# A mixture of experts with its shared expert made for four tiles at a time, and probabilities stored beside the token rows

## The chip, the cores and the metric

One core of a Trainium2 chip (trn2) runs the whole program. The metric is device time in microseconds, the median of several runs; one further execution was taken with the hardware profiler.

## What is computed

Two layers over x of 8 x 256 rows of 512: attention with 16 heads, then a feed-forward part, twice. The change lies in the first feed-forward part, a mixture of 64 experts with a shared expert, over T = 2048 normalised rows `xf`:

```python
scores = jax.nn.softmax(xf @ gate_w.T, axis=-1)          # E = 64
topk_w, topk_idx = jax.lax.top_k(scores, K)              # K = 6
# every expert takes its first CAP = 128 tokens in order, the others are dropped
gx = xp[buf_tok]                                         # xp has a row of zeros at T
gu = jnp.einsum('ech,ehi->eci', gx, gate_up_proj)        # I = 192
g, u = jnp.split(gu, 2, axis=-1)
eo = jnp.einsum('eci,eih->ech', jax.nn.silu(g) * u, down_proj) * buf_w[..., None]
routed = jnp.zeros((T + 1, h), x.dtype).at[buf_tok.reshape(-1)].add(eo.reshape(-1, h))[:T]
shared = jax.nn.silu(xf @ shared_gate_w.T) * (xf @ shared_up_w.T) @ shared_down_w.T   # SI = 384
return (routed + shared).reshape(b, s, h)
```

All matmuls of it are in 32-bit floats, save those that count positions, which are in bf16.

## The kernel before

The program has four blocks: attention `a0`, the mixture `m0` (`mixture`, L1019), attention `a1`, and a last part `m1`. X, 16 tiles of 128 rows (`TILES`), stays in SBUF. In each block every engine has its own list of instructions, in an order written out by hand, and engines meet through semaphores only. SyncE (SP) and ScalarE issue plain DMAs, GpSimd (POOL) the indirect ones.

**Tile stage** (L1184, L1279, L1357; before, each tile by itself). VectorE normalises tile t into `xl` (L1349), SP stores it to the DRAM tensor `token_rows` (L1145), TensorE transposes it (`turn`, L1171), ScalarE copies it to `xT` (L1277). TensorE makes the logits (L1191), then the shared expert's gate and up products, `wide[0]` and `wide[1]`, each as 3 x 4 calls of 128 columns (L1202); a call with 32-bit operands shows as two instructions. Then it transposes tile t+1, multiplies the hidden values of tile t-1 by the down weights (`shared_down`, L1180), and last the choices by triangular ones and by ones (L1213, L1214), which gives every choice its position at its expert (`place`). VectorE takes the maximum of the logits, the probabilities, the best six (`max`, `match_replace`), and, once `place` is there, keeps the choices below 128 and makes for each of the six a slot number in `index` and a weight (21 steps, `ROUTE_OPS`); it also multiplies the hidden values and adds the shared result to X (L1355). ScalarE's exponentials and silus use different tables, so a table load of its own stands in the trace beside them. POOL scatters, six indirect DMAs a tile, pairs of (token, weight) into the DRAM tensor `table` at the slot number (L1472).

**Hand-over.** SP waits for all 96 scatters and loads the table to `tokens` (L1149). POOL gathers for every expert its 128 token rows of 2048 B into one of four `gx` buffers (L1480). TensorE starts on experts when all tiles are done.

**Expert stage.** For expert e TensorE makes 3 x 4 calls on gathered, transposed rows (L1251), transposes those of e+1 (L1230), and makes the down product of e-1 (L1239, L1240). VectorE multiplies that by the tokens' weights from `tokens` into `eo` (L1423), and ScalarE issues its store (L1323). Expert weights, 1.15 MB in three DMAs (L1127 to L1129), have eight buffers (`RING`); SP loads those of e+8 once the down product of e is made. The first eight loads stand ahead of everything else that SP does but the shared weights. POOL's gather of e waits until TensorE has transposed e-4 (`gx_turned`). After the block, `a1` begins by collecting the rows of experts through `index`.

Of the kernel before, what the change touches and what calls it, by code (L numbers as in the profile page):

```python
# [5 lines left out]
F32 = mybir.dt.float32  # L6
# [36 lines left out]
REST = I_N - 128  # L43
T_N = TILES * 128
# [32 lines left out]
class Loaded:  # L77
# [4 lines left out]
    def __init__(self, nc, ctx, X, mem, x):  # L82
        self.X, self.mem, self.x = X, mem, x
        self.x_in = [ctx.enter_context(nc.semaphore(f"x_in{n}")) for n in range(B // 2)]
# [4 lines left out]
    def on_sync(self, sp, batches):  # L89
        for b in batches:  # L90
            sp.dma_start(self.X[:, CT * b:CT * (b + 1), :], self.x[b].rearrange("(t p) n -> p t n", p=128))\
              .then_inc(self.x_in[b // 2], 16)

    def stats_on_vector(self, dve, i):
        dve.wait_ge(self.x_in[i // (2 * CT)], 32)
# [923 lines left out]
def mixture(nc, d, X, mem):  # L1019
# [4 lines left out]
    table = nc.dram_tensor("table", [SLOTS, 2], I32, kind="Internal").ap()  # L1024
    token_rows = nc.dram_tensor("token_rows", [T_N + 1, N], F32, kind="Internal").ap()
    with ExitStack() as ctx:
# [16 lines left out]
        xT = [sb(f"xT{p}", [128, KT, 128], F32) for p in range(2)]  # L1043
        silu = sb("silu", [128, SI], F32)
        hid = [sb(f"hid{p}", [128, SI], F32) for p in range(2)]
        before = sb("before", [128, 128], BF16)
        ones = sb("ones", [128, 128], BF16)
        first_slot = sb("first_slot", [128, E_N], F32)
        first_slot_i = sb("first_slot_i", [128, E_N], I32)
# [4 lines left out]
        pp = sb("pp", [128, E_N + 8], F32)  # L1054
# [4 lines left out]
        kept = sb("kept", [128, E_N], F32)  # L1059
        weight = sb("weight", [128, E_N], F32)  # L1060
        slot = sb("slot", [128, E_N], F32)
        slots8 = sb("slots8", [128, 8], F32)
        dropped = sb("dropped", [128, 8], F32)
        matches = sb("matches", [128, TOP, E_N], F32)
        empty = sb("empty", [128, E_N, 2], I32)
        nought = sb("nought", [1, N], F32)
        choices = sb("choices", [128, TILES, TOP, 2], I32)
        tokens = sb("tokens", [128, E_N, 2], I32)
        gx = [sb(f"gx{r}", [128, N], F32) for r in range(GATHERED)]
# [7 lines left out]
        wide = [pb(f"wide{p}", [128, N], F32) for p in range(2)]  # L1077

        logits, place = (pb(n, [128, N], F32)[:, 0:E_N] for n in ("logits", "place"))
        down = [pb(f"down{p}", [128, N], F32) for p in range(2)]  # L1080

# [5 lines left out]
        wide_made, silu_set, hid_set = sem("wide_made"), sem("silu_set"), sem("hid_set")  # L1087
        chosen_set, place_made, place_read = sem("chosen_set"), sem("place_made"), sem("place_read")
        down_made, added = sem("down_made"), sem("added")
        index_set = sem("index_set")  # L1090
        xl_stored = [sem(f"xl_stored{n}") for n in range(AHEAD)]
        table_clear, scattered, tokens_in = (sem(n) for n in ("table_clear", "scattered", "tokens_in"))
# [15 lines left out]
        def over_tiles(eng, tile):  # L1108

            for t in range(AHEAD):  # L1110
                tile(t, t)
# [707 lines left out]
```

## Time and profile before

| | us |
|---|---|
| runs | 1777.05, 1772.97, 1776.61 (median 1776.61) |
| profiled execution | 1774.07 (span 1772.3) |
| TensorE busy | 1677.9 |
| VectorE, ScalarE, GpSimd busy | 1064.3, 857.2, 749.1 |
| mixture: first instruction to last expert's store issued | about 540 to 1042 |

Times in rows are microseconds from the start of the span unless a view says ns. PE is TensorE, PEld its weight loads, DVE VectorE, ACT ScalarE, POOL GpSimd, SP SyncE; SPq and ACTq mark DMA issues. A row of the instructions in order of time gives start, duration, engine, line of the kernel, operation, what it writes and reads, and in brackets how long the engine was idle before it and who released it.

### The profile page before, as it was taken

What the parts mean: (1) busy time and instruction counts of PE and PEld (TensorE: products, weight loads), DVE (VectorE), ACT (ScalarE), POOL (GpSimd) and SP (SyncE); (2) the same over time, 40 slices, a digit from 0 to 9 for tenths busy, and PEclk for the clock granted to TensorE, in tenths of its full rate; (3) what the DMA queues carried; (4) which work ended last, traced back from release to release, by engine and by line L of the source; (5) the groups of instructions that cost most, each with busy time, mean ns of one, the idle gap of its engine ahead of it and who ended that gap; (6) DMA issues with size and microseconds to landing.
All of it is one profiled execution on the core that took longest, in us unless ns stands there. A gap on an engine that the chain in (4) does not pass through costs nothing. (4 is left out here: it accounts for less than half of the span.)

```text
span 1772.3 us, 28220 instructions
## 1 busy us (share of the span) xinstructions
PE 1677.9 (95%) x9240; PEld 890.2 (50%) x9240; DVE 1064.3 (60%) x2324; ACT 857.2 (48%) x1650; POOL 749.1 (42%) x673
## 2 busy tenths in 40 slices
PE   9899999999996999699999978899999999997998
PEld 6333333333335887588888853333333333336664
DVE  5987888778815777122222248687888787813221
ACT  1376767677642433122222210467766767643443
POOL 5747565766001766311111137867666643000000
PEclk9899999999998999799999988899999999998999
DMA  8454555444218100499999957888778845214000
GB/s 200 79 104 93 113 111 98 96 99 97 68 44 283 38 28 22 144 350 351 349 353 349 321 165 161 155 147 162 143 162 149 151 94 97 68 44 155 0 0 12
DMA packets 123010, 250.59 MB, mean 141 GB/s; under 512 B 24723, under 2 KB 26131, under 8 KB 122517
## 3 DMA queue, kind: packets, MB, share of 16 engines
q1 hardware_dynamic: 92724, 189.61, 40.6%
q0 software_dynamic: 20480, 42.04, 11.6%
q10 hardware_dynamic: 9696, 17.57, 2.8%
q8 instruction: 58, 0.95, 0.2%
q14 instruction: 52, 0.42, 0.1%
HBM read 155.15 MB, written 42.64 MB: 112 GB/s over the span
## 5 line engine op out<-in xcount | busy, mean ns | idle before, releaser
L794 DVE TENSOR_REDUCE a1mx<-a1sc 128x1 f32<-128x512 f32 x512 | 331.0, 683 | 93.1 <-PE a1sc L552 92.4
L794 DVE TENSOR_REDUCE a0mx<-a0sc 128x1 f32<-128x512 f32 x512 | 327.6, 684 | 81.3 <-PE a0sc L552 80.8
L738 ACT ACTIVATE a0probs<-a0st 128x512 f32<-128x512 f32 x512 | 277.6, 594 | 149.3 <-PE a0st L573 147.0
L738 ACT ACTIVATE a1probs<-a1st 128x512 f32<-128x512 f32 x512 | 277.6, 594 | 147.1 <-PE a1st L573 144.1
L1251 PEld LDWEIGHTS m0wide<-m0gxT,m0w 128*128 128x128 f32 x1536 | 183.1, 193 | 31.8 <-issue 31.6
L1251 PE MATMUL m0wide<-m0gxT,m0w 128*128 128x128 f32 x1536 | 183.7, 277 | 1.7 <-ACT m0gxT L1304 1.7
L1480 POOL DMA_INDIRECT m0gx<-token_rows,m0tokens x64 | 60.7, 949 | 237.0 <-PE m0tp L1230 225.9
L587 PE MATMUL a1o_ps<-a1probs,a1vz 128*32 128x512 f32 x1024 | 137.3, 609 | 0.2 <-ACT a1probs L738 0.2
L587 PE MATMUL a0o_ps<-a0probs,a0vz 128*32 128x512 f32 x1024 | 137.2, 608 | 0.2 <-ACT a0probs L738 0.2
L573 PE MATMUL a1st<-a1qst,a1kst 49*128 49x512 f32 x512 | 130.2, 502 | 7.1 <-DMA a1qst<-a1mrow 7.0
L573 PEld LDWEIGHTS a1st<-a1qst,a1kst 49*128 49x128 f32 x512 | 48.6, 184 | 173.4 <-ACT a1probs L738 131.3
L573 PE MATMUL a0st<-a0qst,a0kst 49*128 49x512 f32 x512 | 129.8, 500 | 4.6 <-DMA a0qst<-a0mrow 4.6
L573 PEld LDWEIGHTS a0st<-a0qst,a0kst 49*128 49x128 f32 x512 | 48.5, 184 | 170.5 <-ACT a0probs L738 131.2
L130 POOL DMA_INDIRECT X<-expert_rows,index x72 | 113.7, 1580 | 47.0 <-DMA X<-expert_rows,index 27.6
L1311 ACT ACTIVATE m0sg<-m0wide 128x128 f32<-128x128 f32 x64 | 17.8, 278 | 236.9 <-PE m0wide L1251 236.9
L1472 POOL DMA_INDIRECT table<-m0choices,index x96 | 94.6, 986 | 77.4 <-issue 59.8
L552 PE MATMUL a1sc<-a1kst,a1qst 48*128 48x512 f32 x512 | 121.3, 424 | 5.4 <-DVE a1mx L794 4.0
L552 PE MATMUL a0sc<-a0kst,a0qst 48*128 48x512 f32 x512 | 121.1, 420 | 4.0 <-DVE a0mx L794 1.7
L1431 DVE TENSOR_TENSOR m0hx<-m0wide,m0sg 128x128 f32<-128x128 f32 x64 | 18.7, 292 | 170.7 <-ACT m0sg L1312 170.7
L1423 DVE TENSOR_SCALAR m0eo<-m0down,m0tokens 128x512 f32<-128x512 f32 x64 | 48.0, 751 | 74.7 <-PE m0down L1240 68.8
L940 POOL TENSOR_TENSOR a0shuf<-a0shuf,a0sin_t 128x512 f32<-128x512 f32 x30 | 38.4, 1279 | 114.4 <-DVE a0shuf L786 114.4
L552 PEld LDWEIGHTS a1sc<-a1kst,a1qst 48*128 48x128 f32 x512 | 60.8, 188 | 28.0 <-DVE a1mx L794 13.5
(255 smaller groups left out, 2686.5 us busy)
## 6 DMA issues: line engine op xcount, KB each, us to landing
m0w<-in_gate_up SPq DMA_DIRECT2D x64, 768.0 KB, 6.2
m0w<-in_down SPq DMA_DIRECT2D x64, 256.0 KB, 6.8
expert_rows<-m0eo ACTq DMA_DIRECT2D x64, 256.0 KB, 7.1
a0kst<-a0halves SPq DMA_DIRECT2D x96, 128.0 KB, 4.2
a1kst<-a1halves SPq DMA_DIRECT2D x96, 128.0 KB
a0qst<-a0halves SPq DMA_DIRECT2D x93, 128.0 KB, 4.5
a1qst<-a1halves SPq DMA_DIRECT2D x93, 128.0 KB, 5.5
a0scr_u<-a0u SPq DMA_DIRECT2D x32, 256.0 KB
```

The source lines that it names most:

```text
L130: pool.indirect_dma_start(out=self.X[:, CT * b + t, :], out_offset=None, in_=self.mem["expert_rows"], in_offset=self.offset(CT * b + t, k) ...
L552: pe.matmul(sc[:, sc_use[gs, 2 * pair + e] % BANKS, :], qst[p][at:at + SCORE_K, i, 128 * nt:128 * (nt + 1)], kst[p][at:at + SCORE_K, i, :] ...
L573: pe.matmul(st[:, (n + e) % BANKS, :], kst[p][at:at + SHIFT_K, i, 128 * mt:128 * (mt + 1)], qst[p][at:at + SHIFT_K, i, :], start=True, sto ...
L587: mm = pe.matmul(o_ps[32 * j:32 * (j + 1), :], vz[b % 2][:, mt, QUAD * quad + j, :], probs[g % PROBS][:, j, :], start=(mt == 0), stop=(mt ...
L738: nc.scalar.activation(probs[g % PROBS][:, 2 * pair + e, :], st[:, n % BANKS, :], ACT.Exp, scale=scale).then_inc(exp_set, 1)
L794: dve.tensor_reduce(mx[q % 2][:, col:col + 1], sc[:, sc_use[gs, j] % BANKS, :], AX.X, ALU.max, negate=True).then_inc(max_set, 1)
L940: pool.tensor_tensor(sh, sh, sin_t[:], ALU.mult).then_inc(pool_chain, 1)
L1251: mm = pe.matmul(wide[p][:, 128 * m:128 * (m + 1)], w1[r][:, k, 128 * m:128 * (m + 1)], gxT[p][:, k, :], start=(k == 0), stop=(k == KT - 1))
L1423: dve.tensor_scalar(eo[p][:], down[p][:], weight_of, None, ALU.mult).then_inc(eo_set, 1)
L1431: dve.tensor_tensor(hx[p][:, 0, :], wide[p][:, 128:256], sg[:, 0, :], ALU.mult)
L1472: pool.indirect_dma_start(out=table, out_offset=bass.IndirectOffsetOnAxis(index[:, t, k:k + 1].bitcast(U32), 0), in_=choices[:, t, k, :], ...
L1480: pool.indirect_dma_start(out=gx[e % GATHERED][:], out_offset=None, in_=token_rows, in_offset=bass.IndirectOffsetOnAxis(tokens[:, e, 0:1]. ...
```

## The change

Tiles form four groups of four. The shared expert's first products take all 512 columns of a group in one call, and the work of a group is cut into pieces: six up pieces (gate and up product for each third of the hidden values, 4 calls each) and four down pieces (one tile each). TensorE walks through the tiles with logits, transposes of tile t+4, a piece, places, a piece; eight of the 40 pieces remain behind the last tile. `up` has three PSUM banks, `hid` one buffer for a group; logits and places share a bank. The first four tiles are normalised ahead, and 16 matmuls on `ident` stand ahead of the first transposes.

`token_rows` is 64 columns wider: SP stores a tile's 64 probabilities beside its rows, the table keeps only token numbers (written by the scatters from `names`), and every gather brings rows of 576 values, of which value 512 + e is the weight for expert e. VectorE needs 9 steps for a tile in place of 21; positions over the capacity are cut with one minimum. A `gx` buffer now serves until the weights have been used, so a gather waits for `eo_set` too. SP issues the first eight expert loads one by one behind the tiles' stores, POOL clears the unused parts of buffers between its scatters, ScalarE loads the table of exponentials ahead of its use, and loops of SP, VectorE and the tiles are written out. The loads of x are waited for in two semaphores instead of four.

```diff
+ROW = N + E_N
+FAR = 1 << 20
+GROUP = 4
+PARTS = SI // 128
...
-            for r in range(RING):
-                load_expert(r, r)
             sp.wait_ge(consts_set, CONSTS)
-            sp.dma_start(table.rearrange("(c e) j -> c e j", e=E_N), empty[:]).then_inc(table_clear, 16)
-            sp.dma_start(token_rows[T_N:T_N + 1, :], nought[:]).then_inc(table_clear, 16)
-            sp.dma_start(expert_rows[SLOTS:SLOTS + 1, :], nought[:]).then_inc(table_clear, 16)
-            def rows_of(tensor, t):
-                return tensor[128 * t:128 * (t + 1), :] if isinstance(t, int) else tensor[bass.ds(128 * t, 128), :]
-            def tile(kt, t):
-                n = kt % AHEAD
+            sp.dma_start(table.rearrange("(c e) j -> c (e j)", e=E_N), empty[:]).then_inc(table_moved, 16)
+            sp.dma_start(token_rows[T_N:T_N + 1, :], nought[:]).then_inc(table_moved, 16)
+            sp.dma_start(expert_rows[SLOTS:SLOTS + 1, :], nought[:, 0:N]).then_inc(table_moved, 16)
+            def store_row(t):
                 sp.wait_ge(xl_set, t + 1)
                 own(sp)
-                sp.dma_start(rows_of(token_rows, t), xl[n][:]).then_inc(xl_stored[n], 16)
-            over_tiles(sp, tile)
+                sp.dma_start(token_rows[128 * t:128 * (t + 1), 0:N], xl[t % AHEAD][:])\
+                  .then_inc(xl_stored[t % AHEAD], 16)
+            for t in range(AHEAD):
+                store_row(t)
+            for t in range(TILES):
+                sp.wait_ge(rows_set, t + 1)
+                own(sp)
+                sp.dma_start(token_rows[128 * t:128 * (t + 1), N:ROW], pp[t % 2][:, 0:E_N])\
+                  .then_inc(pp_stored[t % 2], 16)
+                if t + AHEAD < TILES:
+                    store_row(t + AHEAD)
+                if t < RING:
+                    load_expert(t, t)
...
+        PIECES = [("up", 0, n) for n in range(2 * PARTS)]
+        for g in range(1, TILES // GROUP):
+            PIECES += [("up", g, 0), ("down", g - 1, 0), ("down", g - 1, 1),
+                       ("up", g, 1), ("down", g - 1, 2), ("down", g - 1, 3)]
+            PIECES += [("up", g, n) for n in range(2, 2 * PARTS)]
+        PIECES += [("down", TILES // GROUP - 1, j) for j in range(GROUP)]
...
+            def logits_of(t):
+                g, at = t // GROUP, 128 * (t % GROUP)
                 pe.wait_ge(xT_set, t + 1)
-                if kt > 0:
+                if t > 0:
                     pe.wait_ge(ex_set, t)
+                    pe.wait_ge(place_read, t)
...
+            def shared_up(g, n):
+                m, use = n // 2, 2 * PARTS * g + n
+                if g == 0 and n == 1:
+                    pe.wait_ge(weights_in[1], 32)
+                if n == 0:
+                    pe.wait_ge(xT_set, GROUP * (g + 1))
+                if use >= len(up):
+                    pe.wait_ge(silu_set if n % 2 else hid_set, (use - len(up)) // 2 + 1)
+                for k in range(KT):
+                    mm = pe.matmul(up[use % len(up)][:], (sg_w, su_w)[n % 2][:, k, 128 * m:128 * (m + 1)],
+                                   xT[g % 2][:, k, :], start=(k == 0), stop=(k == KT - 1))
+                mm.then_inc(up_made, 1)
+            def shared_down(g, j):
+                t = GROUP * g + j
+                pe.wait_ge(hid_set, PARTS * (g + 1))
+                if t >= 2:
+                    pe.wait_ge(added, t - 1)
+                for m in range(PARTS):
+                    mm = pe.matmul(down[t % 2][:], hid[:, m, 128 * j:128 * (j + 1)], sd_w[:, m, :],
+                                   start=(m == 0), stop=(m == PARTS - 1))
+                mm.then_inc(down_made, 1)
+            def piece(i):
+                kind, g, n = PIECES[i]
+                (shared_up if kind == "up" else shared_down)(g, n)
...
+            for _ in range(16):
+                pe.matmul(route[:, 0:128], ident[:], ident[:], start=True, stop=True)
+            for t in range(AHEAD):
+                turn(t)
             pe.wait_ge(weights_in[0], 32)
             pe.wait_ge(consts_set, CONSTS)
-            over_tiles(pe, tile)
-            shared_down(TILES - 1, TILES - 1, 1)
+            for t in range(TILES):
+                logits_of(t)
+                if t + AHEAD < TILES:
+                    turn(t + AHEAD)
+                piece(2 * t)
+                places_of(t)
+                piece(2 * t + 1)
+            for i in range(2 * TILES, len(PIECES)):
+                piece(i)
...
+            pe.wait_ge(consts_set, CLEARED_RESTS)
+            pe.wait_ge(hid_set, PARTS * TILES // GROUP)
+            pe.wait_ge(added, TILES)
...
+            def table_of_exponentials(n):
+                nc.scalar.activation(warm[:, n:n + 1], ident[:, 0:1], ACT.Exp)
+            for t in range(AHEAD):
+                turned_out(t)
+            table_of_exponentials(TILES)
+            for t in range(TILES):
                 act.wait_ge(nmax_set, t + 1)
-                nc.scalar.activation(ex[:], logits, ACT.Exp, bias=nmax[:], accum_out=total[:])\
-                  .then_inc(ex_set, 1)
-                act.wait_ge(wide_made, 2 * t + 1)
-                if kt > 0:
-                    act.wait_ge(hid_set, t)
-                nc.scalar.activation(silu[:], wide[0][:, 0:SI], ACT.Silu).then_inc(silu_set, 1)
-                if kt < TILES - 1:
-                    if kt > 0:
-                        act.wait_ge(wide_made, 2 * t)
-                    turned_out(t + 1, 1 - p)
-            turned_out(0, 0)
-            over_tiles(act, tile)
+                nc.scalar.activation(ex[:], logits, ACT.Exp, bias=nmax[:], accum_out=total[:]).then_inc(ex_set, 1)
+                if t + AHEAD < TILES:
+                    turned_out(t + AHEAD)
+                if t > 0:
+                    piece_out(2 * t - 1)
+                piece_out(2 * t)
+                table_of_exponentials(t)
+            for i in range(2 * TILES - 1, len(PIECES)):
+                piece_out(i)
...
+            def piece_out(i):
+                kind, g, n = PIECES[i]
+                if kind == "down":
+                    t = GROUP * g + n
+                    dve.wait_ge(down_made, t + 1)
+                    dve.tensor_tensor(X[:, t, :], down[t % 2][:], X[:, t, :], ALU.add).then_inc(added, 1)
+                elif n % 2:
+                    use = PARTS * g + n // 2
+                    dve.wait_ge(silu_set, use + 1)
+                    dve.wait_ge(up_made, 2 * use + 2)
+                    if g > 0:
+                        dve.wait_ge(down_made, GROUP * g)
+                    dve.tensor_tensor(hid[:, n // 2, :], up[(2 * use + 1) % len(up)][:], silu[use % 2][:], ALU.mult)\
+                       .then_inc(hid_set, 1)
...
-                for k in range(TOP):
-                    chain(dve.scalar_tensor_tensor(matches[:, k, :], slot[:], slots8[:, k:k + 1], weight[:],
-                                                   ALU.is_equal, ALU.mult))
-                dve.tensor_reduce(choices_f[:, t, :, 1], matches[:], AX.X, ALU.add).then_inc(index_set, 1)
+                dve.tensor_scalar(index[:, t, :], slots8[:], -1.0, float(SLOTS), ALU.add, ALU.min)\
+                   .then_inc(index_set, 1)
                 assert chain.n == ROUTE_OPS, chain.n
-            chain(dve.memset(pp[:, E_N:E_N + 8], -1.0))
+                piece_out(2 * t)
...
+            def expert_out(e):
+                p = e % 2
                 dve.wait_ge(out_made, e + 1)
-                if ke >= 2:
-                    dve.wait_ge(eo_stored[p], 16 // 2 * (e - p))
-                weight_of = tokens_f[:, e, 1:2] if isinstance(e, int) else tokens_f[:, bass.ds(e, 1), 1]
-                dve.tensor_scalar(eo[p][:], down[p][:], weight_of, None, ALU.mult).then_inc(eo_set, 1)
-            def expert(e, ke, p):
+                if e >= 2:
+                    dve.wait_ge(eo_stored[p], 16 * (e // 2))
+                dve.tensor_scalar(eo[p][:], down[p][:], gx[e % GATHERED][:, N + e:N + e + 1], None, ALU.mult)\
+                   .then_inc(eo_set, 1)
...
             def gather(e):
                 if e >= GATHERED:
                     pool.wait_ge(gx_turned, e - GATHERED + 1)
                     own(pool)
+                    pool.wait_ge(eo_set, e - GATHERED + 1)
+                    own(pool)
                 pool.indirect_dma_start(out=gx[e % GATHERED][:], out_offset=None, in_=token_rows,
-                                        in_offset=bass.IndirectOffsetOnAxis(tokens[:, e, 0:1].bitcast(U32), 0))\
+                                        in_offset=bass.IndirectOffsetOnAxis(tokens[:, e:e + 1].bitcast(U32), 0))\
                     .then_inc(gx_in[e % GATHERED], 16)
```

Left out: declarations of buffers and semaphores, `turn`, `places_of`, the first steps of the choice, ScalarE's `piece_out` (the silu of every even up piece), constants, and the semaphores of x.

## Rows read from the trace of the kernel before

**Rows 1.** The page, part 1: engine, busy us (share of the span) xinstructions

```profile
PE 1677.9 (95%) x9240; PEld 890.2 (50%) x9240; DVE 1064.3 (60%) x2324; ACT 857.2 (48%) x1650; POOL 749.1 (42%) x673
```

**Rows 2.** Busy us by stretches, then granted clock, DMA share, GB/s

```profile
650.00:700.00 50.00, 50.00 (x364) 41.84 (x363) 38.83 (x148) 19.69 (x30) 30.75 (x32) 1.00 0.09 28
...
710.00:720.00 10.00, 0.00 (x0) 0.00 (x0) 0.00 (x0) 0.00 (x0) 5.86 (x6) 0.50 0.04 7
...
880.00:930.00 50.00, 50.00 (x334) 40.44 (x333) 13.36 (x30) 11.33 (x30) 9.47 (x10) 1.00 1.01 354
```

**Rows 3.** Instructions in order of time, first tile: start, duration, engine, line

```profile
550.93 1.94 PE L1191 MATMUL m0logits<-m0gate_w,m0xT 128*128 128x64 f32 x8 [0.77 <-ACT m0xT L1277]
...
552.91 0.22 DVE L1362 TENSOR_REDUCE m0nmax<-m0logits 128x1 f32<-128x64 f32 x1 [3.92 <-PE m0logits L1191]
...
553.05 0.54 DVE L1349 TENSOR_SCALAR m0xl<-X,m0moment,m0rstd 128x512 f32<-128x512 f32 x1
```

**Rows 4.** Instructions in order of time, a steady tile

```profile
672.31 0.54 DVE L1349 TENSOR_SCALAR m0xl<-X,m0moment,m0rstd 128x512 f32<-128x512 f32 x1
...
672.90 0.66 PE L1171 MATMUL m0tp<-ident,m0xl 128*128 128x128 f32 x4
...
673.39 2.74 PE L1180 MATMUL m0down<-m0sd_w,m0hid 128*128 128x512 f32 x6
...
674.57 0.19 DVE L1378 TENSOR_TENSOR m0so_far<-m0so_far,m0chosen 128x64 bf16<-128x64 bf16 x1
...
676.03 1.08 PE L1191 MATMUL m0logits<-m0gate_w,m0xT 128*128 128x64 f32 x8
...
676.95 2.90 PE L1202 MATMUL m0wide<-m0xT,m0sg_w 128*128 128x128 f32 x24
...
679.68 2.84 PE L1202 MATMUL m0wide<-m0xT,m0su_w 128*128 128x128 f32 x24
```

**Rows 5.** Instructions in order of time, last tile to first expert

```profile
703.81 2.82 PE L1180 MATMUL m0down<-m0sd_w,m0hid 128*128 128x512 f32 x6
...
708.64 0.55 DVE L1405 TENSOR_REDUCE m0choices<-m0matches 128x6 f32<-128x384 f32 x1
...
710.05 0.98 POOL L1472 DMA_INDIRECT table<-m0choices,index  x1 [1.51 <-DVE m0choices L1405]
...
716.46 0.98 POOL L1472 DMA_INDIRECT table<-m0choices,index  x1 [0.31 <-issue]
...
718.60 0.33 SPq L1149 DMA_DIRECT2D m0tokens<-table  x1
...
720.65 1.00 POOL L1480 DMA_INDIRECT m0gx<-token_rows,m0tokens  x1 [3.21 <-DMA m0tokens<-table]
...
726.08 4.64 PE L1251 MATMUL m0wide<-m0gxT,m0w 128*128 128x128 f32 x24 [0.77 <-ACT m0gxT L1304]
```

**Rows 6.** Instructions in order of time, one period of the expert stage

```profile
880.99 0.56 PEld L1230 LDWEIGHTS m0tp<-ident,m0gx 128*128 128x128 f32 x4
...
883.73 0.75 DVE L1423 TENSOR_SCALAR m0eo<-m0down,m0tokens 128x512 f32<-128x512 f32 x1 [1.22 <-PE m0down L1240]
...
884.24 0.39 SPq L1128 DMA_DIRECT2D m0w<-in_down  x1
...
885.87 0.56 PEld L1230 LDWEIGHTS m0tp<-ident,m0gx 128*128 128x128 f32 x4
```

**Rows 7.** DMA issues, 760:1020 us: KB each, median us to landing

```profile
m0w<-in_gate_up SPq DMA_DIRECT2D x51, 768.0 KB, 6.2
...
m0w<-in_down SPq DMA_DIRECT2D x51, 256.0 KB, 6.7
...
m0gx<-token_rows,m0tokens POOLq DMA_INDIRECT x53, 6.6
```

**Rows 8.** DMA issues around two single gathers, at 792.28 and at 720.65

```profile
m0gx<-token_rows,m0tokens POOLq DMA_INDIRECT x1, 6.7
...
m0gx<-token_rows,m0tokens POOLq DMA_INDIRECT x1, 3.4
```

More of the change, by code:

```diff
@@ L83, in __init__ @@
         self.X, self.mem, self.x = X, mem, x
[L84 removed]
+        self.x_in = [ctx.enter_context(nc.semaphore(f"x_in{n}")) for n in range(2)]
     def run_of(self, b):
@@ L1058, in mixture @@
         so_far = [sb(f"so_far{p}", [128, E_N], BF16) for p in range(2)]
-        kept = sb("kept", [128, E_N], F32)
-        weight = sb("weight", [128, E_N], F32)
+        first_slot = sb("first_slot", [128, E_N], F32)
         slot = sb("slot", [128, E_N], F32)
         slots8 = sb("slots8", [128, 8], F32)
[L1063 to L1069, printed above, removed]
+        empty = sb("empty", [128, E_N], I32)
+        nought = sb("nought", [1, ROW], F32)
+        names = sb("names", [128, TILES], I32)
+        tokens = sb("tokens", [128, E_N], I32)
+        gx = [sb(f"gx{r}", [128, ROW], F32) for r in range(GATHERED)]
         gxT = [sb(f"gxT{p}", [128, KT, 128], F32) for p in range(2)]
@@ L1076, in mixture @@
         tp = [pb(f"tp{p}", [128, KT, 128], F32) for p in range(2)]
-        wide = [pb(f"wide{p}", [128, N], F32) for p in range(2)]
-        logits, place = (pb(n, [128, N], F32)[:, 0:E_N] for n in ("logits", "place"))
+        up = [pb(f"up{n}", [128, N], F32) for n in range(3)]
+        route = pb("route", [128, N], F32)
+        logits, place = route[:, 0:E_N], route[:, E_N:2 * E_N]
         down = [pb(f"down{p}", [128, N], F32) for p in range(2)]
+        wide = up[0:2]
         weights_in = [sem(f"weights_in{n}") for n in range(2)]
@@ L1172, in turn @@
                 mm.then_inc(turned, 1)
-            def shared_down(t, kt, p):
-                pe.wait_ge(hid_set, t + 1)
-                if kt >= 1:
-                    pe.wait_ge(added, t)
-                for k in range(SI // 128):
-                    mm = pe.matmul(down[p][:], hid[p][:, 128 * k:128 * (k + 1)], sd_w[:, k, :],
-                                   start=(k == 0), stop=(k == SI // 128 - 1))
-                mm.then_inc(down_made, 1)
-            def tile(kt, t):
-                p = kt % 2
+            def logits_of(t):
+                g, at = t // GROUP, 128 * (t % GROUP)
@@ L1434, in expert @@
                    .then_inc(hx_set, 1)
-                if ke > 0:
-                    expert_out(e - 1, ke - 1, 1 - p)
-            dve.wait_ge(tokens_in, 16)
-            for e in range(3):
-                expert(e, e, e % 2)
-            with dve.Fori(1, E_N // 2 - 1) as i:
-                for p in range(2):
-                    expert(2 * i + 1 + p, 3 + p, 1 - p)
-            expert(E_N - 1, E_N - 1, 1)
-            expert_out(E_N - 1, E_N - 1, 1)
+                if e > 0:
+                    expert_out(e - 1)
```

194 lines of the change are left out of this document (91 added, 103 removed).

## Prediction

> **What bounds the kernel now.** I read the page first, for which engine is full, then the busy time by stretches, then the instructions in order of time at three places: the first tile, a steady tile, and the hand-over from routing to the experts. TensorE is busy 1677.9 of 1772.3 us [rows 1], so a gain must either take work off TensorE or fill one of its holes. The stretches show how the mixture runs: full through the tiles, an idle hole of over ten microseconds with the clock down at half (0.50, that is 1.2 GHz), then full again through the 64 experts with the DMA queues at a share of 1.01 and 354 GB/s [rows 2]. So the tile stage is bound by TensorE, the hole by a chain of scatters and transfers, and the expert stage by TensorE with the DMAs as near to their own bound as can be read. Whatever the change does outside the mixture is small, and I treat three places: tile stage, hole, expert stage.
>
> **Tile stage: the matmuls.** Before, TensorE in a steady tile spends 0.49 us on the transposes (672.90 to 673.39), 2.58 on the shared down projection (673.39 to 676.03 less two short place matmuls, six instructions of 512 columns, so 0.43 each), 0.92 on the logits (676.03 to 676.95) and 2.73 us for each half of the shared up projection (676.95 to 679.68, 24 instructions of 128 columns, 0.114 each) [rows 4]. A tile is 9.6 us. After, an "up" piece is 4 calls, 8 instructions of 512 columns: 8 x 0.43 = 3.44 us. There are 24 up pieces, 82.6 us, against 32 x 2.73 = 87.4 before: 4.8 us less. The 16 down pieces stay 2.58 each, 41.3 us.
>
> **Tile stage: new waits on TensorE.** The transposes of tile t+4 now stand directly behind the logits of tile t, and their input is written by VectorE only after it has taken the maximum of those very logits. First tile before: logits end at 550.93 + 1.94 = 552.87, the maximum starts at 552.91, the normalised tile at 553.05 takes 0.54 [rows 3]; TensorE picks it up 0.05 later (672.31 + 0.54 = 672.85, then 672.90 [rows 4]). That is 0.77 us in which TensorE has only waiting instructions, where before two halves of the up projection stood in between. It happens in 12 tiles. The positions to the queue, `places_of`, wait for the choice, which is ready 2.7 us after the logits (674.57 + 0.19, counted from 672.31 - 0.14, when the maximum starts [rows 3, 4]); the turn and one piece cover this. Three one-off waits come on top. Piece 6 needs the copy of tile 7's transposes, made just before: 1.0 us. In tiles 5 and 10 VectorE must write the first part of `hid` of a new group, waits for the fourth down piece of the old one (2t+1 in the list), and only then frees `place`, for which the next logits wait: a pass over 128x512 is 0.75 us [rows 6], plus slot arithmetic and two hand-overs, 1.3 us each time. Ahead of the last four down pieces nothing covers the last product: 1.0 us.
>
> **Tile stage: the sum.** The statistics are the same; the first transposes come at 548.6 instead of 549.05, as three small VectorE instructions now follow the normalising. Four transposes and copies through two buffers end near 551.5, then logits 0.92, the wait 0.77 and turn 4 at 0.49 give 553.6 with some slack for the first piece. From there: 82.6 + 41.3 + 15 logits x 0.92 = 13.8, 11 turns x 0.49 = 5.4, 11 waits x 0.8 = 8.8, 16 pairs of place matmuls at an exposed 0.1 = 1.6, and 1.0 + 2.6 + 1.0, in all 158.1 us: the shared expert ends at 711.7. Before, it ended at 703.81 + 2.82 = 706.6 [rows 5]. So the stage gets about 5 us longer, although its matmuls get cheaper. This already takes the warm clock: before, the first logits ran 1.94 us [rows 3] against 0.92 warm. The 16 warm-up matmuls, 32 instructions at 4.64 / 24 = 0.19 us each cold [rows 5], take some 6 us from 540 and end before 548.6, so they delay nothing. If they don't warm it, 2.5 us come back.
>
> **The hole.** Before, after the last tile's choices (708.64 + 0.55) come 0.86 us to POOL, six scatters at 1.28 us (710.05 to 716.46), the last one landing, the load of the table at 718.60, the gather at 720.65, and the first expert's gate matmuls at 726.08, cold: 4.64 us where 2.90 is the warm price of such a group [rows 4, 5]. After, eight pieces lie behind tile 15's places and one in them: logits of tile 15 end near 683.6, index at about 691 (VectorE waits for piece 31 first), six scatters to 699, table load at 701.0, first gather at 703, landed near 706.5. The shared expert ends at 711.7, so the chain is hidden with 5 us to spare. What is left is the last addition, which TensorE waits for (`added`), 1.0 us, and transposes and copy, 1.5 us: first expert at 714.2, and warm. Gain: 726.08 - 714.2 = 11.9, plus 4.64 - 2.90 = 1.7, together 13.6 us. If the piece order costs twice as many waits as I count, 9; if the turn's wait is hidden after all, up to 17. POOL is not the bound: 7.7 us of scatters and up to 0.5 of a cleared rest per tile against some 8.5 us a tile, in all 128 us, which counted from the first choices at some 555 ends at 683, before the last index.
>
> **Expert stage: where it may be given back.** TensorE repeats every 4.88 us (880.99 to 885.87 [rows 6]) and is never idle [rows 2]. The weight of a token now lies in the gathered row, so a buffer is free only when `eo` has been multiplied, and POOL's gather e waits for `eo_set` of e-4; behind it in POOL stand only later gathers, and for it waits the transposing of expert e on TensorE. Before it waited for the transposes of e-4, 4 periods ahead. Now: transposes of expert a+2 start at 880.99, `eo` of expert a ends at 883.73 + 0.75 = 884.48, POOL reacts after 0.86 (709.19 to 710.05 [rows 5]): issue at 885.34. The transposes of a+4 are due at 880.99 + 2 x 4.88 = 890.75. So 5.4 us are left for a landing, where 4 periods less a little were left before. In general, with L from issue to landing, the period is P = (4.35 + L) / 2 when L is above 5.4.
>
> What is L? Idle queues give 3.4, the loaded stage gives 6.6 in the middle [rows 7, 8]. But the gather will be issued 2.8 us later in the cycle than before, behind the three weight loads. One gather of before was late by chance, issued at 792.28, 2.4 us behind its rhythm: 6.7 [rows 8]. That is the upper row: P = 5.53, 0.65 us per expert. The lower: if the gather lands with the first load of its cycle, nothing is lost. Between them I take that it lands with the second load, issued 884.24, landing after 6.7, that is 890.9 [rows 6, 7]: L = 5.6, and 0.1 for the longer rows, since a longer period also leaves the queues some idle time. P = 5.02, 0.14 more. It holds while weights are reloaded, for about 54 experts: 7.6 us. Bounds: 0 and 0.65 x 54 = 35. The bytes say much the same: now 350 GB/s x 4.88 us = 1.71 MB per expert; 128 rows of 256 bytes more are 0.033 MB, so 4.97 us at the same 350 GB/s.
>
> The Trainium skill, "DMA: Bandwidth & Descriptors" (SWDGE vs HWDGE vs iDMA, and Queues), has packets of at most 4096 B and engines that change between queues at packets. By that, two rows of 2048 B fit a packet and only one of 2304 B, so the gather would need twice the turns; this speaks against the change, and is the last rival below. In the part on bandwidth it puts the HBM limit of a core near 358 GB/s, by which 1.74 MB would take an estimated 4.86 us and the bytes alone would cost nothing; the trace's 354 GB/s agrees with such a limit and doesn't decide it.
>
> **Rest.** The probabilities' stores (128 x 256 B a tile) and expert loads moved behind them in SP's queue: the first load is now issued near 556 and the eighth near 620, wanted from 714 on; tokens' rows now leave earlier. SP's later work, the table load, is behind none of them by then. Taken at nothing; with the cover gone, a load costs its 6.2 us. Nine VectorE steps in place of 21 free about 3 us of VectorE a tile, which was not the bound. The changed waiting for x is met long before: nothing.
>
> **Sum.** The profiled execution took 1774.07 us (span 1772.3). 1774.07 - 13.6 + 7.6 = 1768.1. The median of the runs shown is 2.5 us above the profiled one: 1770.6.
>
> **Rivals.** (1) The gather lands in time, expert stage unchanged: 1776.6 - 13.6 = 1763. For it: the idle time that a longer period leaves, and 3.4 on idle queues [rows 8]; against: 6.6 in the loaded stage [rows 7]. (2) The gather loop binds and the gain is given back: with L = 6.7, +35 - 13.6 gives 1798; with L = 6.2, P = 5.28 and 1785. It decides from P = 5.13 (13.6 / 54 = 0.25), L = 5.9. For it: the row at 792.28. This is the slower side. (3) The tile stage loses more than I count, as one order on TensorE now ties ScalarE, VectorE and itself together: 9 us or less of gain, with 7.6 given back 1775, the same as now; this is also the case in which routing doesn't run ahead. (4) The packet rule: the waiting part of the landing, 6.6 - 3.4 = 3.2, grows by half before the queues run dry: L = 8.2, P = 6.3, +76: 1840.
>
> **How the numbers follow.** My forecast case (P from 4.95 to 5.08, 1766 to 1774) 0.34, rival 1 0.24, rival 2 0.26 (two thirds of it below 1790), rival 3 0.13, rival 4 0.03. A measurement of this kernel tells about 0.3%, 5.3 us. Faster by more: rival 1 and over half of the forecast case, 0.43; within: the rest of it, rival 3, a little of rival 2, 0.29; slower 0.28. The range runs from the largest tile gain with no loss (1776.6 - 17 = 1759) to the smallest with P near 5.35 (1776.6 - 9 + 24 = 1791).
>
> **What would show it.** The first gate matmuls of the experts near 714 at full clock; POOL's gathers waiting for `eo` instead of the transposes; a wait of TensorE's transposes for the DMA of `gx`, and a period of 5.0 in the middle of the stage; 0.8 us of idle behind the logits in twelve tiles. A period of 4.88 makes rival 1 right, above 5.13 rival 2. A first expert after 718 makes the tile sum wrong.

## The result and the profile after

| | before | after |
|---|---|---|
| median of the runs, us | 1776.5 (beside after) | 1819.2 (1813.9 to 1822.9) |
| ratio, 95% interval | | 1.0242 [1.0214, 1.0271] |
| profiled execution (span) | 1774.07 (1772.3) | 1813.94 (1812.2) |
| first expert's gate matmuls begin | 726.08 | 716.06 |
| last `eo` begins | 1040.76 | 1078.32 |

The kernel is 43 us slower. I had forecast 1770.6 us, in a range of 1759 to 1791; the time lies above all of it. The table shows where it went: the experts begin 10 us earlier, as planned, but from their first gate matmuls to the last `eo` they take 362.3 us instead of 314.7.

The page of the kernel after, first line of part 1 (to be read beside [rows 1]) and two rows of part 5:

```profile
PE 1692.1 (93%) x8696; PEld 845.7 (47%) x8696; DVE 1008.2 (56%) x2129; ACT 847.8 (47%) x1653; POOL 749.7 (41%) x672
...
L1512 POOL DMA_INDIRECT m0gx<-token_rows,m0tokens x64 | 61.2, 956 | 305.4 <-DVE m0eo L1465 293.6
...
L1256 PE MATMUL m0tp<-ident,m0gx 128*128 128x128 f32 x256 | 46.7, 305 | 36.4 <-DMA m0gx<-token_rows,m0tokens 35.0
```

POOL's gathers now wait for `eo`, as the new wait demands, and TensorE stood 36.4 us ahead of transposes. Before, it had no such wait in the middle of the stage. The loss is larger than those 36.4 us, as the rows below show.

Busy time by stretches after, the two that answer to [rows 2]:

```profile
710.00:720.00 10.00, 7.75 (x41) 5.12 (x39) 1.75 (x4) 1.52 (x4) 0.00 (x0) 1.00 0.00 0
...
880.00:930.00 50.00, 44.36 (x277) 34.52 (x277) 11.28 (x26) 10.20 (x27) 8.59 (x9) 1.00 0.93 306
```

The hole is gone and the clock stands at 1.00 (2.4 GHz) in it. In the expert stage TensorE makes 277 matmuls in 50 us where it made 334, and the DMA queues move 306 GB/s instead of 354. Both became emptier: neither is the bound. What binds is seen in the instructions in order of time (after, expert stage):

```profile
882.18 0.75 PE L1256 MATMUL m0tp<-ident,m0gx 128*128 128x128 f32 x4 [0.74 <-DMA m0gx<-token_rows,m0tokens]
...
884.69 0.75 DVE L1465 TENSOR_SCALAR m0eo<-m0down,m0gx 128x512 f32<-128x512 f32 x1 [2.02 <-PE m0down L1267]
...
886.23 0.96 POOL L1512 DMA_INDIRECT m0gx<-token_rows,m0tokens  x1 [4.94 <-DVE m0eo L1465]
...
888.12 0.75 PE L1256 MATMUL m0tp<-ident,m0gx 128*128 128x128 f32 x4 [0.79 <-DMA m0gx<-token_rows,m0tokens]
...
892.99 0.56 PEld L1256 LDWEIGHTS m0tp<-ident,m0gx 128*128 128x128 f32 x4
```

Transposes, `eo`, gather: 882.18, 885.44, 886.23. The gather is issued 4.05 us behind the transposes of expert a+2, and is wanted two turns later. The turn up to 888.12 took 5.94 us with a wait at its end; the one up to 892.99 took 4.87 without. So a wait that reads 0.79 us costs 1.07: the last matmuls of the expert, whose end otherwise overlaps the next transposes, run out alone and count as busy. In order of time between 740 and 1030 the transposes repeat every 5.70 us in the mean. In these some 50 turns the waits view has 34 such waits of TensorE's matmuls; only 8 turns keep to less than 4.95 us.

### The profile page after: what moved, and what is told of

It is laid out like the page before. It is cut to its first block and busy times, and to the rows that moved or that the text cites. A ratio compares the mean times of both kernels' runs of the same rounds, so it can differ in the third digit from the quotient of the medians.

```text
span 1812.2 us, 26581 instructions
## 1 busy us (share of the span) xinstructions
PE 1692.1 (93%) x8696; PEld 845.7 (47%) x8696; DVE 1008.2 (56%) x2129; ACT 847.8 (47%) x1653; POOL 749.7 (41%) x672
## 5 line engine op out<-in xcount | busy, mean ns | idle before, releaser
L1278 PEld LDWEIGHTS m0up<-m0gxT,m0w 128*128 128x128 f32 x1536 | 181.4, 192 | 31.9 <-issue 31.9
L1278 PE MATMUL m0up<-m0gxT,m0w 128*128 128x128 f32 x1536 | 182.0, 275 | 1.6 <-ACT m0gxT L1344 1.6
L1351 ACT ACTIVATE m0sg<-m0up 128x128 f32<-128x128 f32 x64 | 17.8, 278 | 241.9 <-PE m0up L1278 241.9
L1500 POOL DMA_INDIRECT table<-m0names,index x96 | 94.7, 986 | 57.5 <-DVE index L1441 31.7
L1475 DVE TENSOR_TENSOR m0hx<-m0up,m0sg 128x128 f32<-128x128 f32 x64 | 18.7, 292 | 165.7 <-ACT m0sg L1352 165.7
L1465 DVE TENSOR_SCALAR m0eo<-m0down,m0gx 128x512 f32<-128x512 f32 x64 | 48.0, 751 | 112.6 <-PE m0down L1267 112.6
L1256 PE MATMUL m0tp<-ident,m0gx 128*128 128x128 f32 x256 | 46.7, 305 | 36.4 <-DMA m0gx<-token_rows,m0tokens 35.0
```

The costliest lines, as they stand in the source:

```text
L1278: mm = pe.matmul(wide[p][:, 128 * m:128 * (m + 1)], w1[r][:, k, 128 * m:128 * (m + 1)], gxT[p][:, k, :], start=(k == 0), stop=(k == KT - 1))
L1465: dve.tensor_scalar(eo[p][:], down[p][:], gx[e % GATHERED][:, N + e:N + e + 1], None, ALU.mult)\
L1500: pool.indirect_dma_start(out=table, out_offset=bass.IndirectOffsetOnAxis(index[:, t, k:k + 1].bitcast(U32), 0), in_=names[:, t:t + 1], in ...
```

## The experiments

Three theories. A: the wait for `eo` closes a loop over the four `gx` buffers, as in my second rival. B: the longer rows cost the time, through bytes or through the gather's own landing. C: the tile stage or the hand-over lost more than I counted.

**The wait alone, in the kernel before.**

```diff
                 if e >= GATHERED:
                     pool.wait_ge(gx_turned, e - GATHERED + 1)
                     own(pool)
+                    pool.wait_ge(eo_set, e - GATHERED + 1)
+                    own(pool)
```

> The kernel before with one part of the change alone: POOL's gather of expert e also waits for eo of expert e-4. Rows stay 2048 B. Theory A (the wait closes a loop of gather, experts and product over four buffers, and its period is (4.35 + landing) / 2): landing near 6.7 to 7.5 us, period 5.5 to 5.9 us, time 1776.5 + 54 x 0.6 to 1.0, that is 1809 to 1830 us. Theory B (longer rows and more bytes on saturated DMA queues are what costs): the wait alone does nothing, 1777 us. Theory C (the tile stage and the hand-over order are the cause): 1777 us.

Measured: 1833.46 us, ratio 1.0319 [1.0281, 1.0357]. Waits between 740 and 1030 us and the DMA issues of 780:1040 (KB each, median us to landing):

```profile
PE m0tp L1230 <- DMA m0gx<-token_rows,m0tokens: 33.0, 26, 2.9
```

```profile
m0gx<-token_rows,m0tokens POOLq DMA_INDIRECT x45, 6.7
```

That is 3.5 us above what I gave theory A (1809 to 1830), and far from 1777. One wait, with rows of 2048 B and everything else as before, costs more than the whole change did. The tile stage is the old one, so C has no share in this. The landing is also telling: 6.7 us, where it was 6.6 with an early issue [rows 7]. That a gather is issued later in the cycle, behind the weight loads, doesn't make it land later. The view has a landing for 22 of these 45 gathers only. In all 45 the transposes start 7.33 us after the issue at the median, which the landing can't exceed. The stage from the first gate matmuls to the last `eo` is 369.3 us, 7 more than after's 362.3. Here the gather is issued 4.29 us behind the transposes of two experts earlier at the median, in after 4.05; half of that 0.24 in 59 turns is an estimated 7 us. Why POOL comes later in this kernel stays open.

**The wait taken away, in the kernel after.** VectorE copies the one column of weights out of `gx` before it makes the hidden product, and `eo` is made from that copy (`kept`), so that the buffer is free over a turn earlier:

```diff
+                dve.tensor_copy(kept[:, e:e + 1], gx[e % GATHERED][:, N + e:N + e + 1])
                 dve.tensor_tensor(hx[p][:, 0, :], wide[p][:, 128:256], sg[:, 0, :], ALU.mult)
...
-                    pool.wait_ge(eo_set, e - GATHERED + 1)
+                    pool.wait_ge(hx_set, e - GATHERED + 1)
```

> The changed kernel, in which VectorE copies an expert's column of weights out of the gathered rows ahead of its hidden product, and POOL's gather waits for that product of e-4 (one and a half periods more room) instead of eo. Rows stay 2304 B. Theory A: period back to 4.88 to 5.0 us, and the 10 to 12 us gained before the first expert remain: 1763 to 1771 us. Theory B: period stays above 5.4, 1800 us or more. Theory C: 1810 us or more.

Measured: 1767.44 us, ratio 0.9945 [0.9928, 0.9962], as theory A had it. Its stretches, and its gathers in the DMA issues of 780:1040:

```profile
780.00:830.00 50.00, 50.00 (x333) 40.44 (x332) 14.39 (x41) 11.31 (x30) 10.00 (x11) 1.00 1.03 363
880.00:930.00 50.00, 50.00 (x326) 39.93 (x325) 14.62 (x43) 12.31 (x33) 9.52 (x10) 1.00 1.01 357
```

```profile
m0gx<-token_rows,m0tokens POOLq DMA_INDIRECT x49, 7.5
```

TensorE is full again and the stage takes 313.0 us. The long rows are still there: they need 357 to 363 GB/s at the old period, and get them. So the bytes bind nothing. The landing of 7.5 us, 0.9 above the 6.6 of short rows, shows what the long rows do cost, but with a gather issued early it is hidden. Against after this one wait is worth 51.8 us, all that the change lost and the 9 that it gains without the wait.

**Short rows, with the wait kept.** The probabilities go into a DRAM tensor of their own, and gathers bring rows of 2048 B. The kernel leaves the weights out: `eo` is multiplied by a column of the token row instead:

```diff
-    token_rows = nc.dram_tensor("token_rows", [T_N + 1, ROW], F32, kind="Internal").ap()
+    token_rows = nc.dram_tensor("token_rows", [T_N + 1, N], F32, kind="Internal").ap()
+    prob_rows = nc.dram_tensor("prob_rows", [T_N + 1, E_N], F32, kind="Internal").ap()
```

> The changed kernel with rows of 2048 B again: probabilities are stored to a tensor of their own and never gathered, and eo is multiplied by a wrong column of gx, so the weights are left out. The wait for eo stays. Theory A: the loop still binds, landing 6.7 to 7.4, period 5.4 to 5.8, 1795 to 1815 us. Theory B: back to a period of 4.9, 1765 to 1770 us.

Measured: 1812.33 us, ratio 1.0200 [1.0162, 1.0237]. The waits between 740 and 1030:

```profile
PE m0tp L1257 <- DMA m0gx<-token_rows,m0tokens: 29.2, 24, 2.3
```

The stage takes 361.4 us, against 362.3 with long rows, and the turns that waited had 7.6 us from issue to transposes, in after 7.5. So B isn't what made the kernel slower, neither by its bytes nor by its landing. The medians of the two kernels lie 7 us apart, of which the stage shows only 0.9; I have two timed executions of this one, so up to 7 us for the long rows are not excluded.

**The queues emptied.** Where an expert's weights would be reloaded, three transfers of 64 KB go in place of 1.15 MB, and old weights are used:

```diff
-                load_expert(e + RING, r)
+                for k in range(3):
+                    sp.dma_start(w1[r][:, k, 0:128], d["gate_up"][e + RING].rearrange("(p t) i -> p t i", t=KT)[:, k, 0:128])\
+                      .then_inc(experts_in[r], 16)
```

> The changed kernel without most of the expert weights of experts 8 to 63: three small pieces stand for each reload, so the experts work on old weights. The wait for eo and the long rows stay. If the landing is long because the gather shares the DMA queues with 1.15 MB of weights: landing 3.4 to 4.5 us, below the 5.4 us of room, period 4.88, 1763 to 1768 us. If the long landing is a property of the late issue or of the long rows themselves: period stays above 5.2, above 1785 us.

Measured: 1767.77 us, ratio 0.9954 [0.9931, 0.9976].

```profile
880.00:930.00 50.00, 50.00 (x327) 39.95 (x326) 13.61 (x31) 11.33 (x30) 9.52 (x10) 1.00 0.50 155
```

```profile
m0gx<-token_rows,m0tokens POOLq DMA_INDIRECT x50, 3.5
```

The wait for `eo` is there and nobody waits behind it: the gathers land in 3.5 us, near the 3.4 of idle queues in [rows 8], well inside the 5.4 us of room. So the loop needs both, the new wait and a landing stretched by the weight loads. That the time equals that of the kernel with the early copy says that nothing else in the expert stage was lost.

**Room between.** The kernel with the copy, its gather one turn later (`hx_set` of e-3), which leaves an estimated 7.4 us:

```diff
-                    pool.wait_ge(hx_set, e - GATHERED + 1)
+                    pool.wait_ge(hx_set, e - GATHERED + 2)
```

> As a_copy (weights copied out, long rows), but the gather of e waits for the hidden product of e-3 instead of e-4: about 7.4 us of room between issue and due time instead of 12.3, where waiting for eo of e-4 leaves 5.4. Theory A by its formula: with a landing of 7.5 the loop is just at its bound, period 4.9 to 5.0, 1767 to 1775 us; landings above 7.4 cost their excess and no more. If not the room but the moment of the issue in the cycle made the landings long: landing still 7.4 or more and the time follows it in the same way; if the wait for eo costs by something else than room (VectorE's or POOL's own handling), 1763 to 1770, no different from a_copy.

Measured: 1783.52 us, ratio 1.0053 [1.0033, 1.0073], 8.5 us above what I expected (1767 to 1775); the stage takes 330.1 us.

```profile
PE m0tp L1257 <- DMA m0gx<-token_rows,m0tokens: 10.6, 17, 2.1
```

The room is about as long as the median landing, 7.5 us, and still a turn costs 0.3 us more than 4.88 in the mean. In the timeline the transposes that waited did so 7.9 to 9.0 us behind their gather's issue. Landings scatter, and only the late ones count: what lands early gives nothing back. The same holds in after: its waiting turns stand 4.9 to 8.5 us behind the issue, 7.5 in the mean. In the kernel before with the wait it is 7.5, though the median of all its landings is 6.7.

**Two repairs of the tile stage.** First, the transposes of tile t+4 go behind a piece instead of directly behind the logits (on top of the copy):

```diff
                 logits_of(t)
-                if t + AHEAD < TILES:
+                if t + AHEAD < TILES and t == 3:
                     turn(t + AHEAD)
                 piece(2 * t)
+                if t + AHEAD < TILES and t != 3:
+                    turn(t + AHEAD)
                 places_of(t)
```

> As a_copy, but on TensorE the transposes of tile t+4 stand behind the first piece of tile t instead of ahead of it (tile 3 keeps its order, since piece 6 needs its copy). Theory: TensorE's 0.8 us of idle behind the logits in ten or eleven tiles lies on the path to the first expert: 8 to 9 us less than a_copy, 1757 to 1761 us, and somewhat more if the clock no longer falls in the tile stage. Rival: the wait only moves to the places (they wait for the choice) or to the next logits: within 2 us of a_copy.

Measured: 1751.19 us, ratio 0.9866 [0.9851, 0.9881], 6 us below the 1757 to 1761 that I expected. The first expert's gate matmuls:

```profile
703.07 2.92 PE L1281 MATMUL m0up<-m0gxT,m0w 128*128 128x128 f32 x24 [0.77 <-ACT m0gxT L1347]
```

That is 18 us earlier than with the copy alone, 721.47, and 13 earlier than in after, 716.06, whose tile stage is the same as the copy's. Eleven moved waits of 0.77 are 8.5 of it. Another part is the first tile, where a wait and a cold piece vanish (instructions in order of time, first with the copy alone, then with the moved transposes; of the piece ahead of them the row has the last six instructions):

```profile
552.29 1.12 PE L1183 MATMUL m0tp<-ident,m0xl 128*128 128x128 f32 x4 [3.75 <-DVE m0xl L1387]
553.20 5.52 PE L1215 MATMUL m0up<-m0xT,m0sg_w 128*128 128x512 f32 x8
```

```profile
548.58 2.74 PE L1215 MATMUL m0up<-m0xT,m0sg_w 128*128 128x512 f32 x6
...
551.27 0.66 PE L1183 MATMUL m0tp<-ident,m0xl 128*128 128x128 f32 x4
```

The rest is the clock later on, seen in the stretch 600:620 of the same two kernels:

```profile
600.00:620.00 20.00, 17.29 (x58) 8.68 (x57) 7.73 (x31) 5.45 (x11) 13.09 (x15) 0.91 0.53 161
```

```profile
600.00:620.00 20.00, 20.00 (x74) 10.70 (x73) 9.55 (x42) 8.80 (x15) 15.70 (x18) 1.00 0.54 164
```

The mean granted clock is 0.91 against 1.00, and TensorE makes 58 against 74 matmuls. What let the clock fall to 1.2 GHz for a part of that stretch I can't tell: the kernel after stood idle there as often (17.29 us busy of 20) at 1.00. Five kernels here have the same tile stage. Between 580 and 620 us two of them (after, short rows) stay at 1.00 and reach the experts at 716.06 and 715.94; one (room between) has one stretch of 20 us at 0.91 and reaches them at 717.98; two (the copy, the emptied queues) have two such stretches, 721.47 and 720.19. So some 5 us of the 18 are a clock that falls in one execution and not in another, and the share of the edit is nearer to the 13. The medians, 16 us apart, are over several executions each.

Second, on top of it, two buffers for `hid` in turn, so that VectorE needn't wait for the last down piece of a group, and the fifth normalising of the first tile put behind its choices:

```diff
-                    if g > 0:
-                        dve.wait_ge(down_made, GROUP * g)
+                    if g > 1:
+                        dve.wait_ge(down_made, GROUP * (g - 1))
...
-                if t + AHEAD < TILES:
+                if t + AHEAD < TILES and t > 0:
                     normalise(t + AHEAD)
...
+                if t == 0:
+                    normalise(AHEAD)
```

> As a_copy_turn, with two hid buffers in turn (a group's first hidden product no longer waits for the fourth down piece of the group before) and tile 4 normalised behind tile 0's choice, so that the first tile doesn't wait on VectorE for a store to land. Theory: another 2.6 us for two waits of the next logits and about 2 to 3 us in the first tile: 1751 to 1757 us. Rival: these waits were covered, within 1.5 us of a_copy_turn.

Measured: 1748.76 us, ratio 0.9844 [0.9831, 0.9858], the fastest kernel here, 27 us below the kernel before, and below the 1751 to 1757 that I expected. The step itself is smaller than expected, 2.4 us instead of about 5, and the intervals of the two kernels overlap. The experts' first gate matmuls begin at 699.17, but on the cold clock, 4.54 us for the group instead of 2.92: 3.9 us earlier in the trace, 1.6 of them given back, 2.4 in the medians.

**A surprise at the start of the block, tested in the kernel before.** POOL's memsets of the unused rows of `w2` and `hx` go between its scatters, as the change has them:

```diff
-            for r in range(RING):
-                last = pool.memset(w2[r][0:128 - REST, 1, :], 0.0)
-            last.then_inc(consts_set, 1)
-            for p in range(2):
-                last = pool.memset(hx[p][0:128 - REST, 1, :], 0.0)
-            last.then_inc(consts_set, 1)
...
+                if t < RING:
+                    pool.memset(w2[t][0:128 - REST, 1, :], 0.0).then_inc(consts_set, 1)
+                elif t < RING + 2:
+                    pool.memset(hx[t - RING][0:128 - REST, 1, :], 0.0).then_inc(consts_set, 1)
```

> The kernel before with one edit: POOL's memsets of the unused parts of the last w2 and hx buffers stand between its scatters instead of at the start, as the change has them; all else is as before. Theory (the two engines shut each other out at this place): in the kernel before one VectorE instruction on 128x16 numbers took 4.07 us while POOL's memset of the unused rows ran, and 0.18 us in the changed kernel, where the memset is elsewhere. So that instruction goes to about 0.2 us here, the first tile's transposes start near 545 instead of 548.6, and the time falls from 1776 by 3 to 4 us, to about 1772.5 (ratio 0.998). Rival 1 (the long instruction has another reason, such as data that had not arrived): it stays at 4 us, and the time is the same, 1776. Rival 2 (the 4 us are hidden): the instruction is short, but the first transposes then wait for something else that came by 548.6 anyway, such as the store of the first tile's earlier rows or a later piece of the routing work, and the time stays at 1776.

Measured: 1772.60 us, ratio 0.9984 [0.9974, 0.9994]. The instructions in order of time, first the kernel before, then this one:

```profile
541.09 4.07 DVE L186 TENSOR_SCALAR m0minus<-m0moment 128x16 f32<-128x16 f32 x1
...
541.35 3.77 POOL L1461 MEMSET m0w<- 64x512 f32 x8
```

```profile
541.28 0.17 DVE L186 TENSOR_SCALAR m0minus<-m0moment 128x16 f32<-128x16 f32 x1
...
545.24 1.11 PE L1171 MATMUL m0tp<-ident,m0xl 128*128 128x128 f32 x4 [7.46 <-DVE m0xl L1350]
```

The instruction falls from 4.07 to 0.17 us, the first transposes come at 545.24 instead of 549.05, and the medians differ by the same 3.8 us (1 to 5 by the interval of the ratio): the theory holds, and both rivals fall. I had carried this instruction over as if the change left it alone.

## Why the prediction was wrong

**Place and mechanism: right.** I had the wait, what is queued behind it, the loop over two turns with P = (4.35 + L) / 2, and kept this loop with a long landing as rival 2, at 0.26. Its price there, 1785 to 1798 us, was too low by the same term as the forecast's. The profile has these steps: gathers wait for `eo`, the transposes wait for `gx`, TensorE and the DMA queues both become emptier.

**The step that failed: the value of L.** I took "that it lands with the second load ... L = 5.6, and 0.1 for the longer rows, since a longer period also leaves the queues some idle time". The runs show three errors in this one term, which was to be 5.7 us and is about 7.5.
- A longer period didn't shorten the gather's landing. Between 780 and 1040 the kernel after has

```profile
m0w<-in_gate_up SPq DMA_DIRECT2D x46, 768.0 KB, 5.2
...
m0gx<-token_rows,m0tokens POOLq DMA_INDIRECT x45, 7.7
```

  The loads of weights gained from the idle time, 6.2 to 5.2 us from before to after, and 7.0 to 5.2 from the kernel with the copy to after, both with long rows. The gather didn't: 7.5 without the loop and 7.7 with it. The 7.7 rests on the 11 of these 45 gathers whose landing the view has; in all 45 the transposes start 7.55 us after the issue at the median, so the gain, if there is one, is small.
- Even the upper bound used a median, 6.7. A turn is lengthened by what lands late and not shortened by what lands early. Turns that waited had 7.5 us in the mean, and the excess over 4.88 was 0.82 us in the mean of all turns.
- The long rows add 0.9 us to the median, not 0.1. In the loop they count for little, as the run with short rows shows.

One part of this term rested on the gather at 792.28, which I took to be late by chance. It is the 18th gather of the block, and the 18th is late by 2.2 to 2.4 us in before, after and the five kernels of the expert stage alike. The other term of P was a little too high: the gather comes 4.05 us behind the transposes, not 4.35. With 4.05 and 7.5 the formula gives 5.78, and 5.70 was measured, since some turns don't wait.

**Its size.** The stage took 362.3 instead of 314.7 us, of which the cold first group had 1.7: 49.3 us, where I had 7.6 and at most 35. I also counted 54 turns; the waits view has 59 gathers released by `eo`. 59 x 0.82 is 48. By medians, with and without the wait, it is 51.8. Two of my sums round loosely and change nothing at 1819: P = 5.35 costs 25 us and not 24, and rival 4 adds up to 1839.

**The tile stage: near the sum, with two slips that nearly cancel.** Experts began at 716.06 instead of 714.2, at full clock: 11.7 us gained in the profiled execution, against 13.6 (bounds 9 and 17). By medians, with the loop opened, it is 1775.9 - 1767.4 = 8.4, just under the lower bound. The profiled execution of after is the lowest of its four, that of the copy the highest of its nine, and the clock in the tile stage differs between them, so the gain is 8 to 12 us and no better known. Routing ran ahead as worked out (table load at 699.53, first gather at 701.54; I had 701.0 and 703). The wait behind the logits, 0.77 by my sum, reads 0.78 in a steady tile, and the wait of the logits for `place_read`, 1.3 by my sum, came twice with 2.3 in all:

```profile
651.76 0.66 PE L1182 MATMUL m0tp<-ident,m0xl 128*128 128x128 f32 x4 [0.78 <-DVE m0xl L1386]
652.25 3.60 PE L1214 MATMUL m0up<-m0xT,m0sg_w 128*128 128x512 f32 x8
...
703.07 10.57 PE L1224 MATMUL m0down<-m0sd_w,m0hid 128*128 128x512 f32 x24 [0.84 <-DVE m0hid L1402]
```

What I missed is at the first tile of after (of the piece at 551.53 the row has seven instructions of eight):

```profile
544.64 1.11 PE L1182 MATMUL m0tp<-ident,m0xl 128*128 128x128 f32 x8 [0.74 <-DVE m0xl L1386]
...
550.44 0.55 DVE L1386 TENSOR_SCALAR m0xl<-X,m0moment,m0rstd 128x512 f32<-128x512 f32 x1 [2.08 <-DMA token_rows<-m0xl]
...
551.04 0.66 PE L1182 MATMUL m0tp<-ident,m0xl 128*128 128x128 f32 x4 [3.02 <-DVE m0xl L1386]
551.53 4.87 PE L1214 MATMUL m0up<-m0xT,m0sg_w 128*128 128x512 f32 x7
```

The first transposes come 4 us earlier than my 548.6, because of the moved memsets. Then the fifth normalising waits for the store of `xl[0]`, which is only on its way; TensorE stands for 3.02 us instead of 0.77, and the piece behind it runs cold, 0.70 us for an instruction of 512 columns where 0.43 was my price. The granted clock is 1.00 up to 551 and 0.70 in 551:554. I had costed the clock with the warm-up matmuls as if they settled it. I had them cold at 0.19 us each, some 6 us; the 32 instructions took 3.81 us at a clock of 1.00. So they kept the clock rather than warmed it, and behind the idle 3 us it was lost. The 4 us gained and the 4 lost at this tile come out near my sum by luck.

**The other rivals.** The gather in time (1): out, since the period isn't 4.88. The tile stage losing more (3): a small part, 2 to 5 us less gain than I counted, but not what made the kernel slower. The packet rule (4): it gave L = 8.2 by a gather that needs a packet per row. The queue rows of 780:1040 (packets, MB, share of the 16 engines) count 49 gathers of short rows, before, and 45 of long rows, after:

```profile
q0 software_dynamic: 3938, 12.89, 15.7%
```

```profile
q0 software_dynamic: 3617, 13.35, 13.9%
```

80 packets a gather in both, for 128 rows: more than one row to a packet on average, at either length. The same view counts 3962 and 3640 packets under 512 B, which is about 16 for each DMA of any kind. Taken off, they leave an estimated 64 packets a gather, two rows each, 4096 B before and 4608 after. The Trainium skill, "DMA: Bandwidth & Descriptors" (SWDGE vs HWDGE vs iDMA), has packets of 4096 B at most, "preferably". By that I had one long row to a packet, 128 for a gather; the 80 of this trace don't bear it out. So the 0.9 us has another reason, which no run here shows.

## What to carry to other kernels

When an edit makes a buffer serve longer, work out the room from its new release to its next use, and set it against the late landings under full load, not against their median. Here a queue that grew emptier gave the gather no room back. One small datum that must outlive a buffer is better copied out: a copy of 0.15 us on an engine with time to spare gave back 52 us. And when an order written by hand puts a wait on the full engine, put independent work between the wait's producer and its user; here that took another 16 us off the medians, 1767.4 to 1751.2, part of it by the clock.

## What the chip showed that I had not expected

An instruction of VectorE on 128x16 numbers took 4.07 us beside POOL's eight memsets of 64x512 and 0.17 without them. The first of the eight started behind it (541.35 against 541.09), and the instruction ended about when they did. The Trainium skill, "SBUF — State Buffer" (Who interferes with whom), has VectorE, in a two-port mode, share a port pair with GpSimd: one of them holds it for its whole instruction while the other fully blocks. The two traces agree with a block of that kind; whether this instruction ran in such a mode, and which of the two held the ports, they don't show.

Under the weight loads a gather of 128 rows lands in 6.6 us (2048 B rows) or 7.5 (2304 B), against 3.5 without them, and, as far as the landings are known, this hardly moves between 306 and 357 GB/s.

POOL's 18th gather comes late in before, after and the five kernels of the expert stage: POOL stands 6.3 us ahead of it in before and with the copy, 7.7 in after. No run here shows why; in the loop it is paid once.
